# A two-layer graph network on one core: the second layer's weight loads move to ScalarE's queue, and the first two units' low parts change places

## The chip, the cores and the metric

The kernel runs on one core of one Trainium2 chip. The core has five engines that run side by side and meet through semaphores: TensorE (PE, matmuls), VectorE (DVE), ScalarE (ACT), GpSimd (POOL) and SyncE (SP), which computes nothing here and issues DMAs. The metric is the device time of one execution in microseconds; less is better.

## The reference

A layer norm and a ReLU of the input are followed by two layers of a graph network over 128 graphs of 64 nodes with 768 features. The result is added to the input.

```python
for l in range(L):                                   # L = 2
    m_left = einsum('bsh,oh->bso', h, W_left[l])
    m_right = einsum('bsh,oh->bso', h, W_right[l])
    u_left = einsum('bih,bjh->bij', h, m_left) / temper
    u_right = einsum('bih,bjh->bij', h, m_right) / temper
    u = u_left * adj_tri + u_left * diag_mask + u_right * swapaxes(adj_tri, 1, 2)
    e = exp(u) * adj
    attention = e / (sum(e, axis=2, keepdims=True) + 1e-10)
    h_lin = einsum('bsh,oh->bso', h, W_lin[l]) + b_lin[l]
    h = relu(layer_norm(matmul(attention, h_lin), ln_a[l], ln_b[l]))
```

## The kernel before

**Units.** The work is cut into 32 units of 8 graphs (512 rows): units 0 to 15 are layer 1, units 16 to 31 layer 2. A unit has three jobs (256 output features of m_left and m_right each) and a linear part with two halves. The scores of a job (`scores(n, par, i)`, line 1876) follow its m, and the attention context of unit n - 1 (`context`, four tiles, line 1893) is computed inside unit n by `next_context`.

**Numbers in two parts.** Every f32 operand is held as a high and a low f16 part, and a product is three matmuls (high by high, low by high, high by low). ACT writes high parts (`m_high`, `h_hi`, `hi` for weights), DVE or POOL the low parts (`m_low`, `first_lo`, `lo` for weights on DVE; `h_lo` on POOL). Products of 2 x 2 blocks are done with seven block products instead of eight, which needs sums of blocks: `h_sum` on POOL, `own_weight_sums(c)` (lines 1138 to 1145) on DVE.

**Unit 0** (`first_unit`, `plain_unit`) uses eight plain block products, since its weights come in as nine f32 chunks while it runs (chunks 0 to 5 the three jobs, 6 to 8 the linear part). `hi(c, step)` and `lo(c, step)` split a chunk: step 0 (768 columns), step 1 and B12 (384 each) for the plain blocks, and steps 2 and 3 (`weight_hi(c, 1)`, `weight_lo(c, 1)`, 768 columns each) for the sums, which only unit 1 and later read. `W_ORDER` lists the order of these pieces, so that one semaphore count says which pieces are ready. In PE's order for unit 0 stand the blocks (1, 11), (1, 22), `scores` 0, (1, 12), (1, 21), (2, 11), (2, 22), `scores` 1, (2, 12), (2, 21), and then the linear blocks with `scores` 2 among them. `scores` of a job wait for all four low parts of its m.

**Rows for the next unit.** While unit n runs, ACT and POOL split the rows of unit n + 1 into pieces in a ring of three buffers (`ring`), and SP transposes each into `hop` (`transpose`, line 495). `h_hi` waits until the transpose three pieces back has landed. `stores` of unit n - 1 to `h_rows` stand in SP's order between the transposes, and `c_center` (line 1366, DVE) of tiles 2 and 3 waits until the stores of tiles 0 and 1 have left the buffer `z`.

**The second layer's weights.** In units 2 to 15 fourteen parts of the second layer's weights are split and kept in DRAM (`next_m`, `next_v`; `load_part`, `keep_part`). At the change of layer they are loaded over the first layer's: `load_weights(0)` to `(2)` load `w_hi` and `w_lo` of a job, `load_weights(3)` and `load_low_weights` load `wv_hi` and `wv_lo`. SP issues them in its own order, in units 15 (`ends`) and 16 (`begins`). Each waits until enough parts are kept (`s_part_out`) and until the last matmul of unit 15 with the old weights is done (`s_p[4]`).

All orders are written by hand, one list for each engine.

Of the kernel before, what the change touches and what calls it, by code (L numbers as in the profile page):

```python
# [31 lines left out]
B12 = 4  # L32
# [16 lines left out]
def build(nc, x, adj_rows, adj_pairs, w_chunks, w_next, b_lin, ln_a, ln_b, out):  # L49
# [13 lines left out]
    with ExitStack() as ctx:  # L63
# [229 lines left out]
        def sums_of(chunks):  # L293
            return [(c, step) for c in chunks for step in (2, 3)]

        W_ORDER = (blocks_of((0, 1)) + blocks_of((2, 3)) + sums_of((0, 1)) + sums_of((2, 3)) + blocks_of((4, 5))
                   + blocks_of((6, 7, 8)) + sums_of((4, 5)) + sums_of((6,)) + sums_of((7,)) + sums_of((8,)))
# [121 lines left out]
        def _(sp):  # L419
# [36 lines left out]

            def load_weights(job):
                parts = JOB_PARTS * (job + 1) if job < 3 else PARTS
                sp.wait_ge(s_part_out, 128 * parts)
                sp.wait_ge(s_p[4], 5 * (NGROUP - 1) + (job + 1 if job < 3 else 5))  # L460
                for s, home in enumerate((w_hi, w_lo) if job < 3 else ()):
                    sp.dma_start(home[:, job].rearrange("p w k c -> p (w k c)"),
                                 next_m[job, s].rearrange("p w f -> p (w f)")).then_inc(s_home[job], 16)
                if job == 3:
                    sp.dma_start(wv_hi[:].rearrange("p w k c -> p (w k c)"),
                                 next_v[0].rearrange("p w f -> p (w f)")).then_inc(s_home[job], 16)


            def load_low_weights():
                sp.dma_start(wv_lo[:].rearrange("p w k c -> p (w k c)"),  # L470
                             next_v[1].rearrange("p w f -> p (w f)")).then_inc(s_home[3], 16)

# [61 lines left out]
            def unit(n, layer, par):  # L534
# [8 lines left out]
                if begins:  # L543
                    load_weights(2)
# [33 lines left out]
                if begins:  # L578
                    load_low_weights()
# [23 lines left out]
                if ends:  # L603
                    load_weights(0)
# [8 lines left out]
                if ends:  # L613
                    load_weights(1)
# [154 lines left out]
        def _(act):  # L769
# [11 lines left out]

            def part_hi(n, step):
# [134 lines left out]
            def first_unit(n, par, nl, r):  # L917
# [13 lines left out]
                h_hi(r, A21)  # L931
                weight_hi(2, 1)
                m_high(n, par, 0, 21)
                weight_hi(3, 1)
                h_hi(r, A22)
                m_high(n, par, 1, 11)
                for step in (0, 1, B12):
                    hi(4, step)
                    hi(5, step)
                h_hi(r, S2)  # L940
                m_high(n, par, 1, 22)
                h_hi(r, S3)
                for step in (0, 1, B12):
                    for c in (6, 7, 8):
                        hi(c, step)
                m_high(n, par, 1, 12)
                h_hi(r, S1)
                m_high(n, par, 1, 21)
                h_hi(r, S4)
                weight_hi(4, 1)  # L950
                place["pair"] = 1
                m_high(n, par, 2, 11)
                bias_hi(n)
                relu(r + 1, 0, nl)
                relu(r + 1, 1, nl)
                weight_hi(5, 1)
                h_hi(r + 1, A11)
                m_high(n, par, 2, 22)
                h_hi(r + 1, A12)
                h_hi(r + 1, A21)  # L960
                m_high(n, par, 2, 12)
                h_hi(r + 1, A22)
                m_high(n, par, 2, 21)
                weight_hi(6, 1)
# [3 lines left out]
                h_hi(r + 1, S3)  # L968
                softmax(n)
# [4 lines left out]
                bank_v_high(n, par, 0, 21)  # L974
                weight_hi(7, 1)
                bank_v_high(n, par, 1, 22)
# [3 lines left out]
            def unit(n, layer, par):  # L980
# [6 lines left out]
                before = not after_plain(n)  # L987
                place["pair"] = 0
# [11 lines left out]
                if is_unit(n, 1):  # L1000
                    weight_hi(8, 1)
# [14 lines left out]
                u2(n, par, 1)  # L1016
                if sums:
                    h_hi(r, S2)
# [13 lines left out]
                m_high(n, par, 1, 21)  # L1032
                if is_unit(n, UNITS - 1):
                    last_weights(n)
                u2(n, par, 2)
# [24 lines left out]
                m_high(n, par, 2, 21)  # L1060
                if prep:
# [38 lines left out]
        def _(dve):  # L1100
# [293 lines left out]
            def first_unit(n, par, r):  # L1394
# [20 lines left out]
                m_low(n, par, 1, 11)  # L1415
                for step in (0, 1, B12):
# [3 lines left out]
                for step in (0, 1, B12):  # L1420
# [8 lines left out]
                own_weight_sums(5)  # L1429
                m_low(n, par, 2, 11)  # L1430
                x_shift(r + 1, 0)
                x_shift(r + 1, 1)
                bias_lo(n)
                weight_lo(4, 1)
                m_low(n, par, 2, 22)
                weight_lo(5, 1)
                m_low(n, par, 2, 12)
                m_low(n, par, 2, 21)
                own_weight_sums(6)
                bank_v_low(n, par, 0, 11)  # L1440
                weight_lo(6, 1)
                bank_v_low(n, par, 0, 22)
                masked(n)
                shifted(n)
# [633 lines left out]
```

## Time and profile before

| | |
|---|---|
| median of 3 runs | 2324.15 us (2321.97 to 2324.46) |
| the profiled execution | 2324.35 us, span 2322.6 us |
| PE busy | 2274.9 us (98%) |
| DVE busy | 1779.5 us (77%) |
| ACT, POOL busy | 927.2, 917.4 us (40% each) |
| DMA engines, all queues | q1 hardware_dynamic 48.6%, 279.48 MB |
| granted TensorE clock, mean | 0.995 |

PE's busy time is the time in which a matmul is in flight. The difference between span and busy time is where it waits or where the kernel starts and ends. The clock is given as a share of full speed: 1.00 is 2.4 GHz and 0.50 is 1.2 GHz; a value between the two is a stretch in which it changed. All SP transfers of this kernel, loads, stores and transposes, are in one queue, q1.

### The profile page before, as it was taken

What the parts mean: (1) busy time and instruction counts of PE and PEld (TensorE: products, weight loads), DVE (VectorE), ACT (ScalarE), POOL (GpSimd) and SP (SyncE); (2) the same over time, 40 slices, a digit from 0 to 9 for tenths busy, and PEclk for the clock granted to TensorE, in tenths of its full rate; (3) what the DMA queues carried; (4) which work ended last, traced back from release to release, by engine and by line L of the source; (5) the groups of instructions that cost most, each with busy time, mean ns of one, the idle gap of its engine ahead of it and who ended that gap; (6) DMA issues with size and microseconds to landing.
All of it is one profiled execution on the core that took longest, in us unless ns stands there. A gap on an engine that the chain in (4) does not pass through costs nothing.

```text
span 2322.6 us, 53682 instructions
## 1 busy us (share of the span) xinstructions
PE 2274.9 (98%) x21674; PEld 1811.0 (78%) x21674; DVE 1779.5 (77%) x3373; ACT 927.2 (40%) x1754; POOL 917.4 (40%) x983
## 2 busy tenths in 40 slices
PE   6899999999999999999989999999999999999998
PEld 6678777788777788777877778877778877778875
DVE  8878888778787788787657677787777777777777
ACT  6344444444444443443423434333333333343332
POOL 3343443443444434434424334344344343343320
PEclk9999999999999999999999999999999999999999
DMA  7334454444445445445685454544554445545531
GB/s 225 82 83 119 116 118 116 114 122 123 102 117 131 105 123 132 102 111 127 185 232 120 105 120 120 130 119 111 117 123 117 130 106 112 130 109 129 130 96 62
DMA packets 493352, 282.91 MB, mean 122 GB/s; under 512 B 413744, under 2 KB 442288, under 8 KB 492080
## 3 DMA queue, kind: packets, MB, share of 16 engines
q1 hardware_dynamic: 493104, 279.48, 48.6%
q8 instruction: 171, 2.80, 0.5%
q14 instruction: 77, 0.63, 0.1%
HBM read 117.57 MB, written 62.72 MB: 78 GB/s over the span
## 4 chain that ended last, share of the span: by engine, by line
PE 92%; DVE 5%; DMA 1%; ACT 1%; issue 1%; POOL 0%; SPq 0%; DVEq 0%; ACTq 0%
PE ps_a L1661 10%; PE ps_a L1659 10%; PE ps_a L1663 10%; PE ps_a L1673 5%; PE ps_a L1677 5%; PE ps_a L1675 5%; PE ps_b L1661 5%; PE ps_b L1659 5%; PE ps_b L1663 5%; PE ps_b L1675 3%; PE ps_b L1673 3%; PE ps_b L1677 3%; PE ps_d L1661 2%; PE ps_d L1659 2%; PE ps_d L1663 2%; PE ps_s L1876 2%
## 5 line engine op out<-in xcount | busy, mean ns | idle before, releaser
L665 POOL TENSOR_TENSOR ring<-xr,ring 128x384 f16<-128x384 f32 x496 | 482.9, 987 | 738.3 <-ACT ring L815 738.3
L1659 PE MATMUL ps_a<-hop,w_hi 128*128 128x256 f16 x2232 | 609.5, 273 | 0.0
L1661 PE MATMUL ps_a<-hop,w_hi 128*128 128x256 f16 x2232 | 609.4, 273 | 0.0
L1663 PE MATMUL ps_a<-hop,w_lo 128*128 128x256 f16 x2232 | 609.2, 273 | 0.0
L863 ACT ACTIVATE m_hi<-stage 128x512 f16<-128x512 f32 x279 | 174.9, 627 | 383.8 <-DVE stage L1193 218.3
L1205 DVE TENSOR_TENSOR m_lo<-stage,m_hi 128x512 f16<-128x512 f32 x279 | 215.4, 772 | 140.5 <-ACT m_hi L863 140.5
L1659 PE MATMUL ps_b<-hop,w_hi 128*128 128x256 f16 x1116 | 304.2, 273 | 1.1 <-DVE stage L1187 1.1
L1661 PE MATMUL ps_b<-hop,w_hi 128*128 128x256 f16 x1116 | 304.2, 273 | 0.0
L1663 PE MATMUL ps_b<-hop,w_lo 128*128 128x256 f16 x1116 | 304.2, 273 | 0.0
L815 ACT ACTIVATE ring<-xr 128x384 f16<-128x384 f32 x496 | 250.9, 512 | 80.3 <-DMA hop<-ring 63.6
L1659 PEld LDWEIGHTS ps_a<-hop,w_hi 128*128 128x128 f16 x2232 | 218.8, 98 | 36.7 <-issue 0.3
L1661 PEld LDWEIGHTS ps_a<-hop,w_hi 128*128 128x128 f16 x2232 | 218.8, 98 | 36.6 <-issue 0.3
L1663 PEld LDWEIGHTS ps_a<-hop,w_lo 128*128 128x128 f16 x2232 | 218.8, 98 | 25.7
L1673 PE MATMUL ps_a<-wv_hi,hop 128*128 128x384 f16 x720 | 234.8, 326 | 0.0
L1675 PE MATMUL ps_a<-wv_lo,hop 128*128 128x384 f16 x720 | 234.7, 326 | 0.0
L1677 PE MATMUL ps_a<-wv_hi,hop 128*128 128x384 f16 x720 | 234.7, 326 | 0.0
L693 POOL TENSOR_TENSOR mask<-mask,tri 128x512 f32<-128x512 f32 x32 | 41.4, 1293 | 354.7 <-DMA mask<-adj_rows 354.7
L1335 DVE BATCH_NORM_STATS2 c_bn<-ps_c 128x6 f32<-128x384 f32 x252 | 128.7, 551 | 43.5 <-PE ps_c L1895 42.5
L1366 DVE SCALAR_TENSOR_TENSOR z<-ps_c,c_mv,a_bc 128x768 f32<-128x768 f32 x125 | 127.2, 1018 | 40.5 <-DMA h_rows<-z 28.0
L1876 PE MATMUL ps_s<-hop,m_hi 128*128 128x64 f16 x1536 | 145.8, 194 | 10.3 <-DVE m_lo L1199 8.8
L1661 PE MATMUL ps_d<-hop,w_hi 128*128 128x256 f16 x558 | 152.1, 273 | 0.0
L1659 PE MATMUL ps_d<-hop,w_hi 128*128 128x256 f16 x558 | 152.1, 273 | 0.0
(345 smaller groups left out, 5291.3 us busy)
## 6 DMA issues: line engine op xcount, KB each, us to landing
h_rows<-z SPq DMA_DIRECT2D x64, 384.0 KB, 3.0
xr<-h_rows SPq DMA_DIRECT2D x64, 384.0 KB, 3.7
xr<-x_rows SPq DMA_DIRECT2D x62, 384.0 KB, 4.0
res<-x_rows SPq DMA_DIRECT2D x62, 384.0 KB, 4.0
out<-z SPq DMA_DIRECT2D x62, 384.0 KB, 3.0
mask<-adj_rows SPq DMA_DIRECT2D x32, 256.0 KB, 2.7
hop<-ring SPq DMA_TRANSPOSE x496, 2.8
next_m<-res SPq DMA_DIRECT2D x54, 128.0 KB, 2.1
```

What stands on the lines that cost most here:

```text
L665: nc.gpsimd.tensor_tensor(to[:, 1, :], piece_at(pair_rows(r), i), to[:, 0, :], ALU.subtract).then_inc(s_lo, 1)
L815: nc.scalar.activation(piece_ring(r, i)[:, 0, :], piece_at(pair_rows(r), i), ACT.Copy).then_inc(s_hi, 1)
L863: nc.scalar.activation(m_at(m_hi, c), m_part(stage[:, slot_of(c), :]), ACT.Copy).then_inc(s_m_hi, 1)
L1205: nc.vector.tensor_tensor(m_at(m_lo, c), m_part(stage[:, slot_of(c), :]), m_at(m_hi, c), ALU.subtract).then_inc(s_m_lo, 1)
L1335: nc.vector.bn_stats(c_bn[:, i % 2, h, :], context_banks(n, i)[h]).then_inc(s_c_bn, 1)
L1659: nc.tensor.matmul(to, w_hi[:, i, w, k, at], h[:, k, :], start=(fresh and oo == 0 and k == 0), stop=False, skip_group_check=True)
L1661: nc.tensor.matmul(to, w_hi[:, i, w, k, at], h[:, HK + k, :], start=False, stop=False, skip_group_check=True)
L1663: ins = nc.tensor.matmul(to, w_lo[:, i, w, k, at], h[:, k, :], start=False, stop=(k == HK - 1), skip_group_check=True)
L1673: nc.tensor.matmul(to, h[:, k, at], wv_hi[:, w, k, :], start=(fresh and k == 0), stop=False, skip_group_check=True)
L1675: nc.tensor.matmul(to, h[:, k, at], wv_lo[:, w, k, :], start=False, stop=False, skip_group_check=True)
L1677: ins = nc.tensor.matmul(to, h[:, HK + k, at], wv_hi[:, w, k, :], start=False, stop=(k == HK - 1), skip_group_check=True)
L1876: nc.tensor.matmul(to, hi, h[:, o % HK, at], start=(o == 0 and blk == 0 and q == 0), stop=False, skip_group_check=True)
```

## The change

ScalarE gets `load_weights`, and SP loses it with `load_low_weights`. Job 0's loads stand after `u2(15, 1)`, job 1's after `m_high(15, 1, 21)`, job 2's after `m_high(15, 2, 21)`, and both linear loads in unit 16 after `u4(16, 0)`. The waits are the same.

In unit 0 the high and low parts of m move ahead of weight sums and splits: (0, 21) ahead of the sums of chunks 2 and 3, (1, 12) and (1, 21) ahead of parts of chunks 6 to 8 and of the sums of chunk 4, and similar moves to the unit's end. In unit 1 the sums and splits of chunk 8 move from before DVE's `c22(1, 0)` to behind `m_low(1, 1, 21)`, and on ACT from before the relus to just before `u2(1, 2)`; SP loads the rows of the second half ahead of the transposes S1 and S4. At the very start one low part is written ahead of a weight split.

```diff
-                   + blocks_of((6, 7, 8)) + sums_of((4, 5)) + sums_of((6,)) + sums_of((7,)) + sums_of((8,)))
+                   + blocks_of((4, 5))[2:] + blocks_of((6, 7, 8)) + sums_of((4, 5, 6, 7, 8)))
...
# SP
-                if begins:
-                    load_weights(2)
...
-                    load_weights(3)
...
-                if begins:
-                    load_low_weights()
...
+                if is_unit(n, 1):
+                    load_rows(n, nl, 1)
                 if sums:
                     transpose(n, r, S1)
                     transpose(n, r, S4)
-                if has_next(n):
+                if has_next(n) and not is_unit(n, 1):
                     load_rows(n, nl, 1)
...
# ACT
+            def load_weights(job):
+                act.wait_ge(s_part_out, 128 * (JOB_PARTS * (job + 1) if job < 3 else PARTS))
+                act.wait_ge(s_p[4], 5 * (NGROUP - 1) + (job + 1 if job < 3 else 5))
+                for s, home in enumerate((w_hi, w_lo) if job < 3 else (wv_hi, wv_lo)):
+                    if job < 3:
+                        nc.scalar.dma_start(home[:, job].rearrange("p w k c -> p (w k c)"),
+                                            next_m[job, s].rearrange("p w f -> p (w f)")).then_inc(s_home[job], 16)
...
                 u4(n, par, 0)
-                if is_unit(n, 1):
-                    weight_hi(8, 1)
+                if begins:
+                    load_weights(3)
...
                 m_high(n, par, 1, 21)
+                if is_unit(n, 1):
+                    weight_hi(8, 1)
...
# DVE, unit 0
                 weight_lo(1, 1)
+                m_low(n, par, 0, 21)
                 own_weight_sums(2)
                 own_weight_sums(3)
-                m_low(n, par, 0, 21)
...
                 m_low(n, par, 1, 22)
-                for step in (0, 1, B12):
+                m_low(n, par, 1, 12)
+                for c in (6, 7, 8):
+                    lo(c, 0)
+                m_low(n, par, 1, 21)
+                for step in (1, B12):
                     for c in (6, 7, 8):
                         lo(c, step)
-                m_low(n, par, 1, 12)
-                own_weight_sums(4)
-                m_low(n, par, 1, 21)
...
# DVE, unit 1
-                    own_weight_sums(8)
...
                 m_low(n, par, 1, 21)
+                if is_unit(n, 1):
+                    own_weight_sums(8)
+                    weight_lo(8, 1)
```

DVE in unit 0, before, from the low part of m (1, 22) to that of m (1, 21) (`m_lo<-ps_a` is (1, 22), `m_lo<-ps_b` (1, 12), `m_lo<-ps_d` (1, 21)):

```order
L1199 SCALAR_TENSOR_TENSOR m_lo<-ps_a,m_hi 128x8x64
L1103 SCALAR_TENSOR_TENSOR wv_lo<-z,wv_hi 128x6x128
L1103 SCALAR_TENSOR_TENSOR wv_lo<-hop,wv_hi 128x6x128 x2
L1103 SCALAR_TENSOR_TENSOR wv_lo<-z,wv_hi 128x3x128
L1103 SCALAR_TENSOR_TENSOR wv_lo<-hop,wv_hi 128x3x128 x2
L1103 SCALAR_TENSOR_TENSOR res<-z,res 128x3x128
L1103 SCALAR_TENSOR_TENSOR res<-hop,res 128x3x128 x2
L1199 SCALAR_TENSOR_TENSOR m_lo<-ps_b,m_hi 128x8x64
L1138 TENSOR_TENSOR v_hi<-v_hi 128x384
L1140 TENSOR_TENSOR v_hi<-v_hi 128x384
L1143 TENSOR_TENSOR v_hi<-v_hi 128x384
L1145 TENSOR_TENSOR v_hi<-v_hi 128x384
L1199 SCALAR_TENSOR_TENSOR m_lo<-ps_d,m_hi 128x8x64
```

The same place of the changed kernel:

```order
L1200 SCALAR_TENSOR_TENSOR m_lo<-ps_a,m_hi 128x8x64
L1200 SCALAR_TENSOR_TENSOR m_lo<-ps_b,m_hi 128x8x64
L1104 SCALAR_TENSOR_TENSOR wv_lo<-z,wv_hi 128x6x128
L1104 SCALAR_TENSOR_TENSOR wv_lo<-hop,wv_hi 128x6x128 x2
L1200 SCALAR_TENSOR_TENSOR m_lo<-ps_d,m_hi 128x8x64
L1104 SCALAR_TENSOR_TENSOR wv_lo<-z,wv_hi 128x3x128
L1104 SCALAR_TENSOR_TENSOR wv_lo<-hop,wv_hi 128x3x128 x2
```

Six splits of 384 columns and the four sums of chunk 4 now stand behind m (1, 21).

SP at the change of layer, before, from the loads of job 2 to the first stores of unit 15 (`h_rows<-z`):

```order
L462 DMA w_hi<-next_m 128x5376
L462 DMA w_lo<-next_m 128x5376
L508 DMA mask<-adj_rows 128x512
L510 DMA adj_e<-adj_pairs 128x256
L565 DMA blin_bc<-b_lin 128x768
L465 DMA wv_hi<-next_v 128x8064
L495 DMA_TRANSPOSE hop<-ring 128x6x128 x4
L470 DMA wv_lo<-next_v 128x8064
L531 DMA h_rows<-z 128x768 x2
```

ACT at the same place of the changed kernel, from `u2(16, 0)` to `t1(16, 1)`:

```order
L819 ACTIVATE stage<-ps_a 128x512
L827 ACTIVATE stage<-ps_a 128x512
L767 DMA wv_hi<-next_v 128x8064
L767 DMA wv_lo<-next_v 128x8064
L793 ACTIVATE xr<-xr 128x768 x2
L851 ACTIVATE m_hi<-stage 128x8x64
L803 ACTIVATE ring<-xr 128x384
L811 ACTIVATE stage<-ps_a 128x512
```

The two linear loads stand together, ahead of the relus of the rows whose transposes SP issues next, and on SP nothing is left between the four transposes and the two stores.

## Rows read from the trace of the kernel before

**Rows 1.** PE's waits, 0 to 180 us: for what, total, times, longest.

```profile
PE ps_s L1876 <- DVE m_lo L1199: 8.8, 2, 7.1
PE ps_c L1893 <- DVE z L1366: 2.7, 1, 2.7
PE ps_b L1659 <- DVE stage L1187: 1.1, 1, 1.1
...
PE ps_a L1712 <- DVE v_lo L1278: 0.8, 1, 0.8
```

**Rows 2.** PE's waits, 1000 to 1400 us, in the same columns.

```profile
PE ps_c L1893 <- DVE z L1366: 6.6, 1, 6.6
PE ps_s L1876 <- DVE m_lo L1205: 1.0, 1, 1.0
```

**Rows 3.** Windows: length, busy PE, PEld, DVE, ACT, POOL, clock, DMA share, GB/s.

```profile
65.00:75.00 10.00, 7.17 (x80) 6.25 (x81) 9.58 (x24) 4.47 (x6) 1.35 (x2) 0.66 0.15 56
130.00:135.00 5.00, 4.23 (x21) 2.70 (x22) 4.85 (x8) 1.15 (x2) 3.83 (x5) 0.66 0.64 126
1204.00:1210.00 6.00, 5.16 (x24) 3.23 (x25) 5.06 (x11) 1.94 (x4) 1.48 (x2) 0.54 0.07 13
```

**Rows 4.** Timeline of DVE in unit 0: start, duration, instruction, idle before.

```profile
58.93 1.27 DVE L1103 SCALAR_TENSOR_TENSOR wv_lo<-z,wv_hi 128x384 f16<-128x384 f32 x1
...
64.25 0.68 DVE L1199 SCALAR_TENSOR_TENSOR m_lo<-ps_b,m_hi 128x512 f16<-128x512 f32 x1
...
67.09 0.68 DVE L1199 SCALAR_TENSOR_TENSOR m_lo<-ps_d,m_hi 128x512 f16<-128x512 f32 x1
...
77.78 0.69 DVE L1199 SCALAR_TENSOR_TENSOR m_lo<-ps_b,m_hi 128x512 f16<-128x512 f32 x1 [1.46 <-ACT m_hi L849]
...
89.90 0.56 DVE L1278 SCALAR_TENSOR_TENSOR v_lo<-ps_d,v_hi 128x384 f16<-128x384 f32 x1 [2.09 <-ACT v_hi L892]
90.38 3.23 DVE L1103 SCALAR_TENSOR_TENSOR wv_lo<-z,wv_hi 128x768 f16<-128x768 f32 x2
93.53 0.55 DVE L1278 SCALAR_TENSOR_TENSOR v_lo<-ps_a,v_hi 128x384 f16<-128x384 f32 x1
```

**Rows 5.** Timeline of DVE in unit 1.

```profile
123.28 1.82 DVE L1103 SCALAR_TENSOR_TENSOR wv_lo<-hop,wv_hi 128x768 f16<-128x768 f32 x2
```

**Rows 6.** Timeline of ACT in unit 1.

```profile
120.67 1.58 ACT L775 ACTIVATE wv_hi<-hop 128x768 f16<-128x768 f32 x2 [2.15 <-DVE hop L1145]
...
151.87 0.60 ACT L831 ACTIVATE stage<-ps_a 128x512 f32<-128x512 f32 x1 [0.76 <-DVE m_lo L1205]
155.09 0.63 ACT L863 ACTIVATE m_hi<-stage 128x512 f16<-128x512 f32 x1 [2.62 <-PE ps_s L1880]
```

**Rows 7.** The chain that ended last, at the change of layer: start, us, what.

```profile
1182.39 8.19 DMA hop<-ring
...
1194.09 9.65 DMA h_rows<-z
1203.77 1.03 DVE z L1366
```

**Rows 8.** Timeline of SP's queue, same stretch: start and length of issuing.

```profile
1174.57 0.52 SPq L465 DMA_DIRECT2D wv_hi<-next_v  x1
...
1193.47 0.57 SPq L470 DMA_DIRECT2D wv_lo<-next_v  x1
```

**Rows 9.** DMA issues, 1090 to 1290 us: KB each, median us to landing.

```profile
h_rows<-z SPq DMA_DIRECT2D x8, 384.0 KB, 3.8
wv_hi<-next_v SPq DMA_DIRECT2D x1, 2016.0 KB, 15.3
wv_lo<-next_v SPq DMA_DIRECT2D x1, 2016.0 KB, 9.3
...
hop<-ring SPq DMA_TRANSPOSE x42, 2.8
```

**Rows 10.** Timeline of ACT in unit 16, where `u4(16, 0)` stands.

```profile
1178.12 0.60 ACT L839 ACTIVATE stage<-ps_a 128x512 f32<-128x512 f32 x1 [2.78 <-PE ps_a L1663]
```

More of the change, by code:

```diff
@@ L454, in keep_part @@
                     sp.dma_start(to, part_split[:, s, 0:count, 0:width]).then_inc(s_part_out, 16)
[L457 to L471, printed above, removed]
             def load_rows(n, layer, j):
@@ L780, in weight_hi @@
                     hi(c, step)
+            def load_weights(job):
[5 more added lines that the diff above has]
+                                            next_m[job, s].rearrange("p w f -> p (w f)")).then_inc(s_home[job], 16)
+                    else:
+                        nc.scalar.dma_start(home[:].rearrange("p w k c -> p (w k c)"),
+                                            next_v[s].rearrange("p w f -> p (w f)")).then_inc(s_home[job], 16)
             def part_hi(n, step):
@@ L968, in first_unit @@
                 h_hi(r + 1, S3)
+                weight_hi(6, 1)
                 softmax(n)
@@ L987, in unit @@
                 before = not after_plain(n)
+                ends, begins = is_unit(n, NGROUP - 1), is_unit(n, NGROUP)
                 place["pair"] = 0
@@ L1016, in unit @@
                 u2(n, par, 1)
+                if ends:
+                    load_weights(0)
                 if sums:
@@ L1032, in unit @@
                 m_high(n, par, 1, 21)
+                if is_unit(n, 1):
+                    weight_hi(8, 1)
                 if is_unit(n, UNITS - 1):
                     last_weights(n)
+                if ends:
+                    load_weights(1)
                 u2(n, par, 2)
@@ L1060, in unit @@
                 m_high(n, par, 2, 21)
+                if ends:
+                    load_weights(2)
                 if prep:
@@ L1409, in first_unit @@
                 weight_lo(1, 1)
+                m_low(n, par, 0, 21)
                 own_weight_sums(2)
                 own_weight_sums(3)
-                m_low(n, par, 0, 21)
+                lo(4, 0)
+                lo(5, 0)
+                m_low(n, par, 1, 11)
                 weight_lo(2, 1)
                 weight_lo(3, 1)
-                m_low(n, par, 1, 11)
-                for step in (0, 1, B12):
+                for step in (1, B12):
                     lo(4, step)
@@ L1419, in first_unit @@
                 m_low(n, par, 1, 22)
-                for step in (0, 1, B12):
+                m_low(n, par, 1, 12)
+                for c in (6, 7, 8):
+                    lo(c, 0)
+                m_low(n, par, 1, 21)
+                for step in (1, B12):
                     for c in (6, 7, 8):
                         lo(c, step)
-                m_low(n, par, 1, 12)
-                own_weight_sums(4)
-                m_low(n, par, 1, 21)
+                m_low(n, par, 2, 11)
+                bias_lo(n)
                 place["pair"] = 1
@@ L1428, in first_unit @@
                 x_stats(r + 1, 1)
-                own_weight_sums(5)
-                m_low(n, par, 2, 11)
+                m_low(n, par, 2, 22)
                 x_shift(r + 1, 0)
                 x_shift(r + 1, 1)
-                bias_lo(n)
+                own_weight_sums(4)
+                m_low(n, par, 2, 12)
+                own_weight_sums(5)
+                m_low(n, par, 2, 21)
                 weight_lo(4, 1)
-                m_low(n, par, 2, 22)
                 weight_lo(5, 1)
-                m_low(n, par, 2, 12)
-                m_low(n, par, 2, 21)
+                bank_v_low(n, par, 0, 11)
                 own_weight_sums(6)
-                bank_v_low(n, par, 0, 11)
-                weight_lo(6, 1)
                 bank_v_low(n, par, 0, 22)
@@ L1444, in first_unit @@
                 shifted(n)
+                weight_lo(6, 1)
                 bank_v_low(n, par, 0, 12)
@@ L1600, in _ @@
             lo(0, 0)
+            first_lo(0, A12)
             place["pair"] = 1
@@ L1603, in _ @@
             lo(1, 0)
-            for i in (A12, A21):
-                for r in range(2):
-                    first_lo(r, i)
+            first_lo(1, A12)
+            for r in range(2):
+                first_lo(r, A21)
             lo(0, 1)
```

46 lines of the change are left out of this document (21 added, 25 removed).

## The prediction, made before the changed kernel was run

> **What bounds the kernel.** I first read the page. PE is busy for 2274.9 us of a span of 2322.6 us, so what a change of order can win lies in the 47.7 us in which PE is idle, and in stretches in which it runs at the lower clock. The second view is PE's waits. In the first 180 us they are, beside the start, which the change hardly touches, 8.8 us in two waits of `scores` for low parts of m (7.1 us, and so 1.7 us for the other), 0.8 us for a low part of the linear block, and in unit 1 1.1 and 2.7 us for DVE's work [rows 1]. At the change of layer they are 6.6 and 1.0 us [rows 2]. The units between have none of note. The third view is the windows: after the waits of 7.1, 2.7 and 6.6 us the granted clock is at 0.50, the level of 1.2 GHz, for part of the time [rows 3]. What that costs is what is lost while PE is busy. From 65 to 75 us 10 x 0.34 = 3.4 us are lost, of which 0 to 1.4 fell on the 2.83 us of waiting in that window; I take 2.5. From 130 to 135 it is 5 x 0.34 = 1.7 us, less 0.4 in the wait itself, 1.3. From 1204 to 1210 it is 6 x 0.46 = 2.8, less 0.84 us of waiting at half speed, 2.3. So the two places of the change hold 8.8 + 0.8 + 1.1 + 2.7 + 2.5 + 1.3 = 17.2 us in units 0 and 1, and 6.6 + 1.0 + 2.3 = 9.9 us at the change of layer.
>
> **Units 0 and 1: what DVE's new order gives.** Before the wait of 1.7 us DVE did the sums of chunks 2 and 3 ahead of the low part of m (0, 21). Eight sums are 4.5 us (four take 2.2, below), and the wait is shorter than that, so it goes: 1.7 us. But this alone hardly lets PE run ahead, since block (2, 22) needs all of chunk 5's splits, and DVE has the same list ahead of those before and after. PE was idle from 60.7 us (67.8 less 7.1) to 67.8 us. It will reach `scores` 1 at 60 us or a little later.
>
> The low part of m (1, 21) stood at 67.09 us [rows 4]. In the change six splits of 384 columns (58.93 to 64.25, 5.3 us) and four sums (from the end of the low part at 64.25, some 64.9, to 67.09, 2.2 us) are behind it. Less 7.5 us it is done at 67.8 - 7.5 = 60.3 us. That is the early end. The splits were slow, though: 1.27 us for the first, 0.9 from start to start on average, where each of the sums of the same width takes 2.2/4 = 0.55 [rows 4]. I read this as DVE and GpSimd working at the same time, and since GpSimd's work is the same, DVE pays it elsewhere: 5.3 - 6 x 0.5 = 2.3 us, if a split takes about what a sum does when alone. The late end is 62.6 us. I take 61.8. `scores` 1 starts 6.0 us earlier, and since the wait is then some 1.5 to 2 us, I expect no low clock behind it: 2.5 us more. For the moment PE is 8.5 us ahead.
>
> **What is handed back in unit 0.** DVE had next to no idle time, so PE runs into it again. The next gate is the block (0, 21) of the linear part, at which PE already waited 0.8 us for the low part at 93.53 us [rows 1, 4]. What DVE can save ahead of that one is its idle time, 1.46 + 2.09 us, and the split of 3.2 us (chunk 6) that moves behind it [rows 4]: 6.8 us. So 8.5 ahead becomes 6.8 ahead, with waits of 1 to 2 us in two places. Chunk 6's split now stands ahead of DVE's `edges`, for which PE's sum of exponentials waits. That costs 0.7 us: 6.1 us are left when unit 1 begins. The bounds are 3 us (GpSimd's sums, which now start earlier, slow the whole list) and 8.5 us.
>
> **Unit 1.** Chunk 8's sums (2.2 us, as chunk 4's) and its split (1.8 us) leave the stretch before `c22(1, 0)` and tile 1's centring [rows 5]. 4.0 us against waits of 1.1 and 2.7 in a row: a wait of about 0.8 us is left, because the statistics of the next rows still stand there and ACT's relus wait for a POOL round trip. Of 1.1 + 2.7 + 1.3 = 5.1 us, 4.3 are won. The work comes back in the middle of the unit. There ACT issues `u2(1, 2)` at 151.87, right when the low part of m (1, 21) is done, and `scores` 1 end at 155.09 [rows 6]; PE then starts the product that needs `u2`. In the change `u2` stands behind the high parts of chunk 8's sums, which wait for the sums: 151.9 + 2.2 + 1.6 (of the 1.58 us at 120.67 [rows 6]) + 0.6 = 156.3 us. PE waits 156.3 - 154.9 = 1.4 us there, a new wait. The transposes S1 and S4 of unit 2's rows wait for chunk 8's low part too, to 151.9 + 2.2 + 1.6 + 1.8 = 157.5 us; behind them on SP are a store and the transposes of the second half, whose pieces ACT writes only after `u2` and two relus, so I cost them at nothing; if that cover went, each us would show in unit 2. Unit 1 gives 4.3 - 1.4 = 2.9 us.
>
> Both together: 6.1 + 2.9 = 9.0 us, bounds 4 and 13.
>
> **The change of layer.** The chain names two transfers [rows 7]. The first transpose of unit 17's rows was issued at 1182.39 and took 8.19 us where 2.8 is the median [rows 9]; it landed at 1190.6, just after `wv_hi`, issued at 1174.57 [rows 8], landed (1174.6 + 15.3 = 1189.9). ACT's ring stood still for it, `wv_lo` and the stores went out only at 1193.47 and 1194.09, and the store landed at 1203.7, just after `wv_lo` (1193.5 + 9.3 = 1202.8). Both times a short transfer waited for a long one ahead of it in the same queue. Then DVE's centring of tile 2 ran and PE went on at 1204.84, 6.6 us late.
>
> In the change three of the four loads go out in unit 15, behind `u2(15, 1)` and later, when unit 15's stores of tiles 0 and 1 have been issued, and only the fourth is left for unit 16: 4.13 MB behind `u4`, at 1178.7 us [rows 10]. SP's rows give 0.5 to 0.6 us for an issue [rows 8], which ACT now pays eight times, 4 to 5 us, in places where it mostly waits for PE or DVE anyway, as at this one (2.78 us [rows 10]); I cost 0.5 us, with 0 and 2 as ends. If transposes pass the big load in the other queue, they land in about 4 us (2.8 alone [rows 9]), the stores go out near 1190 and land by 1196, and the centring is done before PE asks at 1204.8 - 6.6 = 1198.2. All of 9.9 us less 0.5 is won: 9.4.
>
> If they don't pass, the first transpose lands when the load does: taking `wv_hi`'s 15.3 us for both halves (it had job 2's loads ahead of it), at 1194.0, 3.4 us later than before. The stores then go out at 1197.5 with nothing ahead, land 3.8 us later [rows 9] at 1201.3, and PE goes on at 1202.3, 2.5 us earlier. With the clock's 2.3 and less 0.5 it is 4.3 us.
>
> The Trainium skill bears on which it is. DMA: Bandwidth & Descriptors, section "Queues, rings and completion order", says that an engine goes round the queues that have work, a packet at a time; by that the transposes pass, though each packet of 10 to 16 KB has its turn. The same page's section "Issuing engines are not separate DMA queues" says that issuing from several engines only saves the issuing time; by that the second sum would hold. No row of this kernel shows two loaded queues at once.
>
> I take 9.0 us, near the first end, since both delays have the mark of a line [rows 7 to 9], and a line of its own ends it; but stores that land at 1196 leave only a microsecond before PE asks. Bounds 4 and 9.9.
>
> **Sum.** 9.0 + 9.0 = 18.0 us. The profiled execution took 2324.35 us, and the median of the runs, 2324.15, stands 0.2 below, which is nothing here. 2324.35 - 18.0 = 2306.35; I say 2306 us.
>
> **Rivals.**
> *The big load still blocks.* The queue is new but the transfers share it in effect, as worked out: 9.0 + 4.3 = 13.3 us, 2311 us. For it: the load is now in one piece of 4.13 MB right ahead of the transposes. Against it: both delays ended within 1 us of the big load's end, as in a line.
> *DVE gives unit 0 back.* DVE was busy 9.58 of 10 us at 65 to 75 us [rows 3], its list is the same in sum, and PE's lead is eaten at the linear blocks: unit 0 gives 1 us only, unit 1 2.9. 1 + 2.9 + 9.0 = 12.9, 2311 us. Against it are DVE's 3.55 us of idle time and the splits that move behind the gate.
> *Slower: the four loads starve the transposes.* If small packets get one turn for each of 10 to 16 KB, a transpose in unit 15 or 16 ends only when the load does, ACT stands at the ring at each of the four, and each costs as much as the one delay before, 9.9 us: 2324.35 - 9.0 + 3 x 9.9 = 2345 us. It decides from 4.8 us a load on ((9.0 + 9.9)/4). Against it: in unit 15 jobs 0 and 1 were loaded in one line with the transposes, and PE had no wait there [rows 2].
> *It doesn't do what it says.* ACT stands at the wait for the last kept part, and the load goes out late. Against it: its stores stand in SP's order before everything of unit 16, and SP issued the first big load of unit 16 at 1174.57 with the same wait behind it [rows 8]. If it did, the time would be near that of the first rival at worst, some 2311 us.
>
> **Chances.** Forecast (2302 to 2308) 0.5; the load still blocks 0.2; DVE gives it back 0.17; both, or a new wait that I don't see, up to 2319, 0.05; slower 0.04; late load 0.04. The range is 2300 to 2315: the lower end has unit 0 and 1 at 13 and all 9.9 (2301), the upper end about both poor bounds (4 + 4 = 8, 2316). Faster or slower is said from 0.2% (4.6 us) on, about what a measurement of this kernel can tell. Faster 0.91, same 0.05, slower 0.04.
>
> **What would show it.** PE's waits: `scores` on m_lo L1200 in all under 3 us instead of 8.8; no window below 0.9 of the clock at 65 to 75 us; a new wait of 1 to 2 us of the product behind `scores` 1 in unit 1 for ACT's `stage`; no wait for z near 1200 us, and transposes in 1180 to 1190 us landing in under 5 us. ACT's DMA issues are 0.4 to 0.6 us each. I would be wrong if PE waits in unit 15, if the transposes beside `wv_hi` still take 8 us, or if unit 1 doesn't start some 6 us earlier (PE's first L1659).

## The result: 5 us faster, where 18 were predicted

| | before | changed kernel |
|---|---|---|
| median of 19 runs each | 2323.14 us (2320.44 to 2325.30) | 2318.55 us (2316.20 to 2319.83) |
| ratio | | 0.9978, 95% interval 0.9972 to 0.9985 |
| span of the profiled execution | 2322.6 us | 2317.0 us |
| PE busy | 2274.9 us | 2274.7 us |
| granted clock, mean | 0.995 | 0.997 |

The change makes the kernel 0.22% faster. The forecast was 2306 us with a range of 2300 to 2315, so the time fell outside it. The profiled executions differ by 5.6 us.

PE's waits of the changed kernel from 0 to 180 us (for what; total, times, longest), which answer to [rows 1]; the first line, 15.7 us at the start, is left out:

```profile
...
PE ps_a L1718 <- DVE v_lo L1279: 2.3, 1, 2.3
PE ps_s L1882 <- DVE m_lo L1200: 2.1, 1, 2.1
PE ps_b L1706 <- DVE b_bc L1104: 1.5, 1, 1.5
PE ps_a L1665 <- ACT stage L819: 1.2, 1, 1.2
PE ps_c L1899 <- DVE z L1367: 0.2, 1, 0.2
```

The 8.8 us of `scores` are 2.1, unit 1's wait for z is 0.2 instead of 2.7, and that for DVE's stage is gone. New are 1.5 us more for the low part of the linear block (2.3 instead of 0.8) and the 1.2 us for `u2` that the prediction named. The 1.5 us for a split of chunk 5 (which `place` names `b_bc`, the buffer that the chunk lies in) are new by 0.7 us only, since the kernel before waited 0.8 us at the same matmuls, for a transpose:

```profile
PE ps_b L1700 <- DMA hop<-stage: 0.8, 1, 0.8
```

The same view from 1000 to 1400 us, which answers to [rows 2]:

```profile
PE ps_a L1679 <- DVE stage L1217: 4.5, 2, 2.4
PE ps_s L1882 <- DVE m_lo L1206: 4.3, 2, 3.9
```

The wait for z of 6.6 us is gone, and 8.8 us of other waits stand in its place, where there were 7.6 in all. Here nothing was gained.

The chain that ended last, from unit 15 to unit 16 (start, us, what; it answers to [rows 7]):

```profile
1115.21 8.59 DMA hop<-ring
...
1127.31 11.77 DMA xr<-h_rows
...
1143.76 10.72 DMA hop<-ring
...
1181.66 10.77 DMA hop<-ring
1192.88 0.62 ACT m_hi L851
1193.53 0.99 DVE m_lo L1206
```

There are four slow short transfers now instead of two. ACT's timeline says what was issued just ahead of each, and where ACT then stood (start, length, instruction; in brackets the idle time before it and what ended it):

```profile
1112.52 0.35 ACTq L764 DMA_DIRECT2D w_hi<-next_m  x1
...
1126.36 0.33 ACTq L764 DMA_DIRECT2D w_hi<-next_m  x1
...
1137.19 0.84 ACT L793 ACTIVATE xr<-xr 128x768 f32<-128x768 f32 x1 [3.67 <-DMA xr<-h_rows]
...
1143.66 0.33 ACTq L764 DMA_DIRECT2D w_hi<-next_m  x1
...
1154.51 0.52 ACT L803 ACTIVATE ring<-xr 128x384 f16<-128x384 f32 x1 [3.26 <-DMA hop<-ring]
...
1177.10 0.33 ACTq L767 DMA_DIRECT2D wv_hi<-next_v  x1
...
1192.46 0.52 ACT L803 ACTIVATE ring<-xr 128x384 f16<-128x384 f32 x1 [9.58 <-DMA hop<-ring]
```

Each load goes out 0 to 5 us ahead of transposes or of the rows for the next half, and each time these need 8.6 to 11.8 us. From the last, ACT's idle time of 9.58 us runs through `m_hi` and DVE's `m_lo` to PE's wait of 3.9 us. Issuing itself takes 0.33 to 0.35 us for these four and 0.46 to 0.70 us for the low halves behind them, 3.6 us for all eight, a little less than the 4 to 5 predicted.

The windows of those four stretches (length, busy PE, PEld, DVE, ACT, POOL, clock, share of the 16 DMA engines, GB/s) show what is scarce:

```profile
1112.00:1124.00 12.00, 12.00 (x145) 10.61 (x143) 9.66 (x21) 5.26 (x11) 5.09 (x6) 1.00 1.04 331
1126.00:1139.00 13.00, 13.00 (x148) 10.93 (x147) 3.41 (x8) 3.30 (x5) 0.00 (x0) 1.00 0.96 323
1144.00:1155.00 11.00, 10.14 (x101) 6.37 (x98) 6.39 (x10) 2.64 (x7) 5.02 (x5) 1.00 1.01 304
1177.00:1192.00 15.00, 13.66 (x120) 11.43 (x117) 8.41 (x17) 5.01 (x9) 3.30 (x4) 1.00 0.97 295
```

The 16 DMA engines are all busy in all four (0.96 to 1.04). A queue of its own gives the load no engines of its own.

The theory after this reading: units 0 and 1 won 8.0 us (PE's sum of exponentials in unit 1's linear part starts at 167.35 us instead of 175.34), and the loads lose some 2.4 us net at the change of layer (8.0 less the 5.6 us between the profiled executions), since they now stand right ahead of short transfers that the chain needs. The rivals were that the lead of units 0 and 1 is lost later in any case, that the second queue is at fault, that the size of the load's rows is, and that ACT's issues or waits cost the time.

### The profile page after: what moved, and what is told of

The parts are those of the page before. It is cut to its first block, busy times and chain, and to the rows that moved or that the text cites. A ratio compares the mean times of both kernels' runs of the same rounds, so it can differ in the third digit from the quotient of the medians.

```text
span 2317.0 us, 53682 instructions
## 1 busy us (share of the span) xinstructions
PE 2274.7 (98%) x21674; PEld 1810.7 (78%) x21674; DVE 1780.0 (77%) x3373; ACT 927.6 (40%) x1754; POOL 917.5 (40%) x983
## 3 DMA queue, kind: packets, MB, share of 16 engines
q10 hardware_dynamic: 1152, 12.39, 1.4%
## 4 chain that ended last, share of the span: by engine, by line
PE 88%; DVE 5%; DMA 3%; POOL 1%; issue 1%; ACT 1%; SPq 0%; DVEq 0%; ACTq 0%
PE ps_a L1665 10%; PE ps_a L1667 10%; PE ps_a L1669 10%; PE ps_a L1679 5%; PE ps_a L1683 5%; PE ps_a L1681 5%; PE ps_b L1667 5%; PE ps_b L1669 5%; PE ps_b L1665 5%; PE ps_b L1679 2%; PE ps_b L1681 2%; PE ps_b L1683 2%; PE ps_d L1667 2%; PE ps_d L1665 2%; PE ps_d L1669 2%; PE ps_s L1882 2%
## 5 line engine op out<-in xcount | busy, mean ns | idle before, releaser
L1667 PE MATMUL ps_d<-hop,w_hi 128*128 128x256 f16 x558 | 152.1, 273 | 0.0
L1669 PE MATMUL ps_d<-hop,w_lo 128*128 128x256 f16 x558 | 152.1, 273 | 0.0
```

Of the source, the lines that this page charges most:

```text
L1667: nc.tensor.matmul(to, w_hi[:, i, w, k, at], h[:, HK + k, :], start=False, stop=False, skip_group_check=True)
L1669: ins = nc.tensor.matmul(to, w_lo[:, i, w, k, at], h[:, k, :], start=False, stop=(k == HK - 1), skip_group_check=True)
```

## The experiments

Each run's ratio is to runs of the kernel before taken on the same chip with it. The experiments come from three chips, whose medians for the kernel before are 2323.24, 2323.43 and 2323.76 us (2323.14 in the table above), so a difference in us between runs of two chips can be off by some 0.6 us beside their intervals.

**Units 0 and 1 alone** (`e1_front`). The changed kernel with `load_weights` and `load_low_weights` back on SP, at their old places.

```diff
-                if begins:
-                    load_weights(3)      # ACT; likewise 0, 1, 2
...
+                if begins:
+                    load_weights(2)      # SP
...
+                if begins:
+                    load_low_weights()
```

> Only the new orders of units 0 and 1; the loads of the second layer's weights stay where they were on SP. Theory (units 0 and 1 won 8.0 us, the loads on ACT's queue cost 2.4 us net at the change of layer): about 8 us faster than before, 2315, ratio 0.9966, and the 6.6 us wait of PE for z is back. Rival (the lead from units 0 and 1 is lost on the way, whatever is done with the loads): 5 us faster or less, 2318 and more.

Measured: 2313.71 us, ratio 0.9962 (0.9950 to 0.9975), so 9.7 us faster than the kernel before beside it (2323.43) and 4.8 faster than the changed kernel. PE's waits from 1000 to 1400 us:

```profile
PE ps_c L1905 <- DVE z L1373: 6.1, 1, 6.1
```

The lead of units 0 and 1 is not lost. The first rival falls.

**The loads alone** (`e2_loads`). The kernel before with only the loads moved to ACT, at the places of the changed kernel.

```diff
                 u2(n, par, 1)
+                if ends:
+                    load_weights(0)      # ACT; 1, 2 and 3 likewise, and SP's go
```

> Only the loads on ACT's queue; units 0 and 1 as before. Theory: 2 to 3 us slower than before, 2325.5, ratio 1.001; PE waits at the change of layer for a stage of DVE and for m_lo in place of z. Rival (the loads are worth what was predicted, and it is units 0 and 1 that gave their lead back): 5 to 9 us faster.

Measured: 2326.25 us, ratio 1.0014 (1.0005 to 1.0023): 2.8 us slower. The same two waits stand at the change of layer without any change in units 0 and 1:

```profile
PE ps_a L1668 <- DVE stage L1211: 4.3, 2, 2.7
PE ps_s L1871 <- DVE m_lo L1200: 3.9, 2, 3.5
```

9.7 faster and 2.8 slower make 6.9, against 4.6 for both; the intervals (2.9 us to either side for the first run, 2.1 for this one) are wide enough for that. The move of the loads as a whole does harm.

**Small rows** (`e3_rows`). The changed kernel with another layout of `next_m` and `next_v` in DRAM, which cuts the rows of each load into seven.

```diff
-        next_m = nc.dram_tensor("next_m", (3, 2, P, 7, HK * PART), F16, kind="Internal").ap()
+        next_m = nc.dram_tensor("next_m", (3, 2, 7, P, HK * PART), F16, kind="Internal").ap()
...
-                        nc.scalar.dma_start(home[:, job].rearrange("p w k c -> p (w k c)"),
-                                            next_m[job, s].rearrange("p w f -> p (w f)"))
+                        nc.scalar.dma_start(home[:, job].rearrange("p w k c -> p w (k c)"),
+                                            next_m[job, s].rearrange("w p f -> p w f"))
```

> The changed kernel, but next_m and next_v lie in DRAM block by block, so that each of the eight loads on ACT's queue is made of rows of 1.5 or 2.25 KB instead of 10.5 or 15.75 KB; same bytes, same places, same number of issues. Theory (the transposes take turns with the rows of the load, and the size of a row sets how long): transposes beside a load land in 4 to 6 us instead of 8.6 to 11.8, PE's waits at the change of layer fall under 3 us, 2307 to 2311. Rival (the load takes the bandwidth, whatever its rows): transposes still land in 8 to 12 us, 2318. Second rival (small rows make the load itself slow): loads take 20 us and more, and PE waits for them or longer for the transposes, over 2320.

Measured: 2319.54 us, ratio 0.9984 (0.9975 to 0.9993). ACT's queue in the page (packets, MB, share of 16 engines) and the chain:

```profile
q10 hardware_dynamic: 7296, 12.39, 1.7%
...
1114.02 9.89 DMA hop<-ring
1127.51 12.24 DMA xr<-h_rows
1145.76 11.37 DMA hop<-ring
1181.62 10.31 DMA hop<-ring
```

7296 packets carry the bytes of 1152 in the changed kernel, and the short transfers are as slow as before. My theory at this point, that the size of a row sets how long a transpose waits for its turn, is wrong. The first rival holds: the load takes the engines, whatever its rows.

**A seventh of the bytes** (`e8_seventh`). The changed kernel with the same instructions and waits, but one block of seven in each load. The other six blocks of the second layer's weights are left out, so its output is not the reference's; it only measures time.

```diff
-                        nc.scalar.dma_start(home[:, job].rearrange("p w k c -> p (w k c)"),
-                                            next_m[job, s].rearrange("p w f -> p (w f)"))
+                        nc.scalar.dma_start(home[:, job, 0:1].rearrange("p w k c -> p (w k c)"),
+                                            next_m[job, s, :, 0:1].rearrange("p w f -> p (w f)"))
...                                             # next_v likewise
```

> The changed kernel with only the first of seven blocks in each of its eight loads, 1/7 of the bytes, with the same issues and waits; the other six blocks keep the first layer's weights. Theory (the bytes of the load hold the short transfers): transposes land in about 4 us, PE's waits at the change of layer under 1 us, 2306 or a little less. Rival (ACT's issues and waits cost it): still over 2314.

Measured: 2306.40 us, ratio 0.9926 (0.9913 to 0.9940), 12.1 us below the changed kernel. There is no wait of PE from 1000 to 1400 us. The four windows:

```profile
1112.00:1124.00 12.00, 12.00 (x145) 10.62 (x143) 9.66 (x21) 5.50 (x11) 6.22 (x8) 1.00 0.56 165
1126.00:1139.00 13.00, 13.00 (x148) 10.92 (x147) 6.06 (x12) 6.59 (x12) 2.75 (x3) 1.00 0.44 138
1144.00:1155.00 11.00, 11.00 (x76) 6.78 (x73) 8.74 (x15) 5.05 (x12) 7.38 (x8) 1.00 0.47 82
1177.00:1192.00 15.00, 15.00 (x169) 13.02 (x168) 11.31 (x22) 5.44 (x10) 10.60 (x12) 1.00 0.41 107
```

The DMA engines are half busy, PE has no gap, and the time comes down to the one predicted, though in a kernel that lacks most of the bytes which the prediction kept. ACT's issues and waits are all still there and show no loss, so what is lost comes with the bytes of the loads.

**Which loads** (`e9_job3`, `e10_jobs012`). The seventh in some loads, the whole in the others; these two leave blocks of weights out as well.

```diff
             def load_weights(job):
+                blocks = 1 if job in (0, 1, 2) else 7     # e9_job3; (3,) in e10_jobs012
...                                                       # the loads take 0:blocks
```

> The changed kernel with 1/7 of the bytes in the loads of jobs 0, 1 and 2 (the other six blocks keep the first layer's weights) and the whole of job 3's. In the changed kernel PE waits 3.9 us for m_lo behind this load, and its clock falls. Theory (each load costs what its own wait and clock show): 5 to 6 us over the run with all loads at a seventh, 2311 to 2312. Rival (the loads only cost because they follow one another): under 2 us over it, 2308.

> The changed kernel with job 3's load at 1/7 of its bytes and jobs 0 to 2 whole. Theory: the two waits for DVE's stage in unit 15, 4.5 us, and the clock behind them, 6 to 7 us over the run with all loads at a seventh, 2312 to 2313; the two differences add up to the 12 us between that run and the changed kernel. Rival: under 2 us over it, 2308.

Measured: job 3 whole 2310.78 us, ratio 0.9947 (0.9932 to 0.9962), 4.4 us over all sevenths; jobs 0 to 2 whole 2312.98 us, ratio 0.9958 (0.9944 to 0.9971), 6.6 us over. Their waits at the change of layer, job 3's first:

```profile
PE ps_s L1883 <- DVE m_lo L1207: 3.5, 1, 3.5
PE ps_c L1900 <- DVE z L1368: 0.7, 1, 0.7
```

```profile
PE ps_a L1680 <- DVE stage L1218: 4.1, 2, 2.4
PE ps_a L1680 <- DVE stage L1227: 0.7, 1, 0.7
```

The two make 11.0 of the 12.1 us, so the costs about add up and both parts have one. Their sizes are rough: by the ratios they are 4.9 and 7.4 us, and each run's interval is some 3 us to either side. So both agree with what was expected (5 to 6 and 6 to 7 us); the three smaller loads cost some 2.2 us each on average. Of these, job 0 shows no wait of PE behind it in the changed kernel (PE is busy for all 12.00 us of the window from 1112).

**One queue, same places** (`e7_sp_same`). All loads on SP again, in front of the same short transfers that they stand in front of in the changed kernel.

```diff
+                if ends:
+                    load_weights(0)
                 if sums:
                     transpose(n, r, S2)
...
+                    sp.wait_ge(s_u4, 3 * fast_before(n) + 1)
                     load_weights(3)
+                    load_low_weights()
...                                              # jobs 1 and 2 likewise
```

> One queue again: the loads on SP, but at the places that ACT's have in the changed kernel: job 0 ahead of S2, job 1 ahead of the rows of the second half, job 2 behind the first transpose of that half, job 3 behind u4(16, 0). Theory (place, not queue): transposes and rows behind a load wait 8 to 12 us as in the changed kernel, 2317 to 2322. Rival (the second queue is at fault): about 2313.7, as with the loads at SP's own places.

Measured: 2319.65 us, ratio 0.9984 (0.9974 to 0.9993). The chain:

```profile
1113.72 8.77 DMA hop<-ring
1127.29 11.27 DMA xr<-h_rows
1143.97 9.94 DMA hop<-ring
1179.91 11.60 DMA hop<-ring
```

The same four transfers within 1 us of the changed kernel's, with everything in one queue.

**Second queue, other places** (`e6_late`). The loads stay on ACT, but later. In the trace jobs 1 and 2 go out within about 1 us of SP's times in `e1_front` and job 0 some 5 us later, but `wv_hi` at 1179.50 instead of 1165.66 us, behind the transposes that it stood ahead of on SP, and `wv_lo` at 1193.74 instead of 1183.45.

```diff
                     relu(r + 1, 1, nl)
+                if ends:
+                    load_weights(0)
...
                     h_hi(r + 1, A22)
+                if ends:
+                    load_weights(1)
...
                     h_hi(r, A22)
+                if begins:
+                    load_weights(3, (0,))    # wv_hi; wv_lo behind S3
...
```

> The changed kernel with the loads still on ACT's queue, at the places that SP's had: job 0 behind the relus of the second half in unit 15, job 1 behind that half's A22, job 2 behind t1(16, 0), wv_hi behind A22 in unit 16, wv_lo behind S3. Theory (it is the place that costs, not the queue): no wait for z, m_lo or a stage over 2 us at the change of layer, 2308 to 2313. Rival (two loaded queues hold the transposes wherever the load stands): waits as in the changed kernel, 2317 and more.

Measured: 2310.48 us, ratio 0.9943 (0.9930 to 0.9955), 8.1 us faster than the changed kernel. One wait is left at the change of layer, somewhat longer than expected:

```profile
PE ps_a L1683 <- DVE stage L1230: 2.4, 1, 2.4
```

With the run before it this settles the question: the same places in the other queue change 1.1 us, within the intervals, and other places in the same queue 8.1 us. So the place of a load decides. In a second queue, at places with fewer awaited transfers behind them, it comes out 3.2 us below the loads at SP's places in SP's queue (2313.71), though the intervals of the two overlap (from 0.9950 to 0.9955). Unit 15's first stores went out at 1184.81 us there, 9 us ahead of `wv_lo`, where in `e1_front` they went out at 1184.07, right behind it at 1183.45, and the 6.1 us wait for z is gone. I take that for the reason; no run changes it alone.

**In pieces** (`e4_pieces`, `e5_pieces`). As `e1_front`, with all loads on SP and the new orders of units 0 and 1, but `wv_hi` and `wv_lo` are cut into 14 DMAs of 0.29 MB, dealt out between the transposes and stores of unit 16.

```diff
+            def load_pieces(count):
+                for c in range(place["piece"], place["piece"] + count):
+                    sp.dma_start((wv_lo if c >= 7 else wv_hi)[:, c % 7].rearrange("p k c -> p (k c)"),
+                                 next_v[c // 7, :, c % 7]).then_inc(s_home[3], 16)
...
                     for i in (A11, A12, A21, A22):
                         transpose(n, r, i)
+                        if begins:
+                            load_pieces(1)
```

> New orders of units 0 and 1, all loads on SP as before, but the two linear loads cut into 14 pieces of 0.28 MB: three ahead of the first transpose of unit 17's rows, one behind each of the next eight transposes, one behind the first two stores, two at the end. Theory (a transfer waits for the bytes of a load that stand ahead of it): the first transposes land in 4 us or less, the stores go out early, the 6.6 us wait for z goes and no other comes, 2306 to 2309. Rival (the sum of the bytes in the stretch decides, not their place): the wait for z stays at 4 us or more, 2312 and more.

Measured: 2312.68 us, ratio 0.9954 (0.9941 to 0.9966). The time is near the rival's, but not for its reason: the wait for z is gone, and the last pieces came too late.

```profile
PE ps_a L1693 <- DMA wv_lo<-next_v: 5.2, 1, 5.2
```

I had looked only at who waits behind the pieces, not at when PE needs them. The second run sends the last seven earlier.

```diff
                 if begins:
-                    load_pieces(1)
+                    load_pieces(3)
...
-                            load_pieces(1)
+                            load_pieces(2 if i == S2 else 1)
...
-                if begins:
-                    load_pieces(2)
```

> As the run with 14 pieces, but the last seven go out earlier: three behind the first two stores, two behind S2, one behind S3, one behind S1, none after that, so the last is issued some 5 us earlier. There PE waited 5.2 us for wv_lo. Theory (each piece lands some 5 us after its issue and the short transfers between the pieces are hardly held): that wait goes, with the clock it cost, no other over 1 us comes, 2306 to 2308. Rival (the seven pieces now hold the transposes and stores): PE waits 3 us and more for z or m_lo again, 2311 and more.

Measured: 2306.52 us, ratio 0.9925 (0.9913 to 0.9938). All that PE waits for from 1000 to 1400 us is:

```profile
PE ps_a L1691 <- DVE stage L1247: 0.2, 1, 0.2
```

This is a whole kernel with all its bytes, 12.0 us faster than the changed kernel, 7.2 faster than `e1_front`, from which it differs only in the pieces, and level with the run that loads a seventh. Its window over all of the pieces (same columns as above) shows that full DMA engines alone do no harm; what counts is how much of a load stands ahead of a transfer that is awaited:

```profile
1164.00:1200.00 36.00, 36.00 (x391) 31.41 (x390) 23.85 (x48) 13.66 (x26) 15.76 (x17) 1.00 1.01 273
```

**Unit 0 alone** (`e11_unit0`). As `e1_front`, with unit 1's old order.

```diff
                 u4(n, par, 0)
+                if is_unit(n, 1):
+                    weight_hi(8, 1)          # ACT; DVE's sums and split of chunk 8 likewise
```

> Only unit 0's new order; unit 1 (chunk 8's sums and splits, the rows of its second half) and the loads as before. The prediction's terms were 6.1 us for unit 0 and 2.9 us for unit 1. By these it is 6.1 us faster than before, 2317.5, and about 3 us slower than the run with both. Rival (unit 1 gives nothing, since the work comes back in its middle): as the run with both, 2314. Second rival (unit 0's part alone leaves DVE's waits in unit 1 longer, as PE arrives earlier): under 4 us faster than before, 2320.

Measured: 2317.95 us, ratio 0.9978 (0.9969 to 0.9987), 5.3 us faster than before. With both it was 9.7, so unit 1 gives 4.4, though the intervals of the two runs overlap (0.9969 to 0.9975). The old waits of unit 1 are back:

```profile
PE ps_c L1903 <- DVE z L1371: 2.7, 1, 2.7
...
PE ps_b L1669 <- DVE stage L1192: 1.1, 1, 1.1
```

## Why the prediction was wrong

All three signs of being wrong that the prediction names came: PE waited in unit 15 (2.0 and 2.4 us for `stage`), a transpose beside the linear loads took 10.77 us, and unit 1 started 4.0 us earlier in the profile instead of some 6. The first two are the miss.

**Unit 0, predicted 6.1 us: right in mechanism, about right in size.** Alone it is 5.3 us (2317.95; 3.0 to 7.2 by the interval). `scores` 1 waited 2.1 us where "some 1.5 to 2" stood. In the changed kernel's profile PE starts unit 1 at 102.9 us instead of 106.9, only 4.0 earlier; with unit 0's order alone it is 101.0, 5.9 earlier. What lies between is the wait for the low part of the linear block, 2.3 us against 1.4, and the clock behind it. Windows of the changed kernel:

```profile
85.00:90.00 5.00, 2.65 (x15) 1.35 (x14) 3.93 (x5) 3.30 (x7) 3.63 (x4) 0.93 0.36 94
90.00:95.00 5.00, 5.00 (x24) 2.56 (x23) 4.91 (x8) 2.89 (x7) 2.37 (x2) 0.72 0.24 48
```

and of the run with unit 0's order alone:

```profile
85.00:90.00 5.00, 3.56 (x22) 1.97 (x21) 3.92 (x6) 3.45 (x7) 3.47 (x3) 1.00 0.48 119
90.00:95.00 5.00, 5.00 (x32) 3.09 (x30) 4.90 (x9) 2.93 (x8) 2.37 (x2) 1.00 0.29 57
```

The clock in the changed kernel fell part of the way to its lower level while PE was busy without a pause: 5 x 0.28 = 1.4 us. The prediction took away the low clock at 65 to 75 us, and it did go, but it put none behind the wait that it moved to 88 us. That cost is not there in every execution. In `e6_late`, with unit 0 as in the changed kernel, PE waits 2.8 us at this place and the clock stays up:

```profile
85.00:90.00 5.00, 2.19 (x15) 1.12 (x13) 3.93 (x6) 3.42 (x7) 3.56 (x3) 1.00 0.36 90
90.00:95.00 5.00, 5.00 (x32) 3.11 (x31) 4.90 (x9) 2.94 (x8) 2.37 (x2) 1.00 0.27 53
```

Over all profiles with the new order of unit 0, unit 1 starts between 100.7 us (`e5_pieces`) and 103.2 (`e8_seventh`), so one profile gives unit 0's gain only to some 2.5 us.

**Unit 1, predicted 2.9 us: 4.4 by the runs.** In the profile it is 8.0 less 4.0 = 4.0 us. Both old waits went, but for 0.2 us where 0.8 was put, and the new one for `u2` is 1.2 where 1.4 was. The waits make 3.8 - 0.2 - 1.2 = 2.4 of the 4.0 us; the rest is the low clock of the kernel before [rows 3]. It too comes and goes: with unit 0 alone PE waits the same 2.7 and 1.1 us, and behind them the clock is at 1.00:

```profile
125.00:130.00 5.00, 5.00 (x46) 4.04 (x45) 4.85 (x8) 1.30 (x3) 3.81 (x4) 1.00 0.71 139
```

Together the two units gave 9.7 us by the runs (5.8 to 11.6 by the interval) and 8.0 in the profile, for a forecast of 9.0.

**The change of layer, predicted 9.0 us, bounds 4 and 9.9: this step failed.** It is 2.8 us slower by the loads alone, 2.4 by the profile (8.0 - 5.6). The step that failed is "If transposes pass the big load in the other queue, they land in about 4 us", which was taken to hold. They don't pass: the first one took 10.77 us. The Trainium skill, DMA: Bandwidth & Descriptors, "Queues, rings and completion order", has an engine go round its queues packet by packet, which I read as passing. The trace doesn't agree with that reading, neither with 1152 packets nor with 7296. The Trainium skill, DMA: Bandwidth & Descriptors, "Issuing engines are not separate DMA queues", says that DMAs from all of them run on the same 16 engines and that only issuing time is saved. This case agrees: 2318.55 us in two queues and 2319.65 in one.

The other end of the bounds, 4.3 us won, was wrong too. It let one transpose wait for one load and put its landing at 1194.0 us; it landed at 1181.66 + 10.77 = 1192.4, so that was near. But it followed only the stores and z behind it. The wait for z did go, and PE waited 3.9 us by the other path from that transpose, through the ring, `m_hi` and `m_lo`, and 4.5 us in unit 15 behind the loads there, which this end put at nothing. It was the rival called slower that had the mechanism: transposes in unit 15 and 16 that end only when the load does, ACT standing at the ring. It was priced at 9.9 us a load where 2.2 to 4.4 was measured, with 4.8 as the point at which it would decide (its own sum gives 4.7), so it ended on the faster side, as a loss of 12 us within a gain of 17. And it was given 0.04, for a reason that doesn't hold: "in unit 15 jobs 0 and 1 were loaded in one line with the transposes, and PE had no wait there". Before, job 0's load was issued at 1135.62, behind that half's rows (1133.16), and job 1's behind its four transposes; the next transposes after job 0's load went out at 1145.08, 9 us later. The change puts them at 1112.52, ahead of S2, and at 1126.36, half a microsecond ahead of the rows (1126.82). I took a row that spoke for one place as if it spoke for the queue.

**What the sum would have been.** With a seventh of the bytes the change gives 17.4 us, for 18.0 predicted, and `e5_pieces` with all of them 17.2. The nearness is in part luck: units 0 and 1 gave 9.7 instead of 9.0, which leaves 7.7 of the 9.0 us put on the change of layer, and neither run is the kernel that was predicted. But it shows that ACT's issues and waits, which the prediction priced at 0.5 us, are not what is missing. The 12.1 us that are missing come with the bytes, of which 12.39 MB stand ahead of short transfers in the changed kernel and 1.77 MB in `e8_seventh`.

**The other rivals.** The time fell where the prediction had "both, or a new wait that I don't see, up to 2319", with 0.05. There were new waits, but their mechanism is that of the rival called slower. "The big load still blocks" was right on the transposes behind job 3, but knew nothing of unit 15. "DVE gives unit 0 back" is out with 5.3 us. "It doesn't do what it says" is out as well: the loads went out at 1112 to 1177 us.

## What to carry to other kernels

A big load delays the short transfers issued behind it while it is under way (here up to 8 us after it), so place it by two lists: who issues a short transfer soon after it and is waited for, and when its data is first read. A second queue changes neither. Other places for the loads took 4.8 to 8.1 us off the changed kernel here, and the two linear loads in pieces between the transfers 12.0. When a row shows a load doing no harm, note what stood behind it there before that row is used for another place.

## What the runs showed of the hardware

- Two loaded queues share the 16 DMA engines: at a share of 0.96 to 1.04, transposes of 2.8 us alone took 8.6 to 10.8 us beside a load of 2.75 or 4.13 MB in another queue, about what they took behind it in the same queue (8.8 to 11.6). The share alone doesn't tell: with the linear loads in 14 pieces it was 1.01 for 36 us, and no transpose from 1105 to 1215 us took over 6.6 us.
- Cutting a load's rows into seven, with 7296 packets instead of 1152, left the load about as long (14.5 us to landing for `wv_lo`, 14.2 in the changed kernel) and the transposes as slow (9.9 to 11.4 us). Why transposes don't get through between its packets is open; no run here takes it apart.
- The clock behind a PE wait of 1 to 3 us differed between executions with the same instructions there. In the two windows from 85 to 95 us it was 0.93 and 0.72 in the changed kernel and 0.79 and 0.87 with units 0 and 1 alone (both behind a wait of 2.3 us), 1.00 and 1.00 with unit 0 alone (a wait of 1.4), and 1.00 and 1.00 in `e6_late` behind a wait of 2.8. Behind waits of 1.1 and 2.7 us in unit 1 it was 0.66 for 5 us before [rows 3] and 1.00 with unit 0 alone. No run here shows what decides it.
